# Attention output turned with picked columns, copied out by ScalarE, with rows and normalising on GpSimd

## The edit

The four transposes of the output (stationary operand: the copied output, 128 x 128; moving operand: the identity) become four plain float32 matmuls whose moving operand `pick` has 68 columns: those of the identity that hold data, 17 for each of four groups of rows. Their result has 272 columns and lies in one bank with the 128 columns of the transposed maxima. One ScalarE copy takes all 400 columns out of PSUM, negated. GpSimd then makes the high and low row from that copy and normalises the output; VectorE keeps the reciprocal, one step later. GpSimd's loop over the batches is written out. In the diff, hunks that only declare tiles and semaphores are cut.

```diff
+TURNED = 2 * NT * VC
+TCOLS = TURNED + P
...
@@ -313,6 +317,11 @@
             nc.gpsimd.affine_select(out=ident[:], in_=ident[:], compare_op=ALU.not_equal, fill=1.0, base=0,
                                     pattern=[[-1, P]], channel_multiplier=1).then_inc(ident_set, 1)
             nc.gpsimd.memset(v_st[:], 1.0).then_inc(consts_set, 1)
+
+            nc.gpsimd.memset(shared.pick[:], 0.0).then_inc(shared.pick_set, 1)
+            pool.wait_ge(shared.pick_set, 1)
+            nc.gpsimd.affine_select(out=shared.pick[:], in_=shared.pick[:], compare_op=ALU.not_equal, fill=1.0, base=0,
+                                    pattern=[[-32, 4], [-1, VC]], channel_multiplier=1).then_inc(shared.pick_set, 1)
             pool.wait_ge(b2_loaded, 16)
 
             def constant_rows(r):
...
+        ot = sb("turned", [P, TCOLS])
...
+        pick = shared.pick[:].rearrange("p g c -> p (g c)")
+        turned = ot[:, 0:TURNED].rearrange("p (n c) -> p n c", c=VC)
...
@@ -803,12 +817,35 @@
             for r in range(EARLY_PAIRS, UN):
                 nc.gpsimd.memset(ks[r][:].bitcast(F32), 1.0).then_inc(stacks_set, 1)
 
+            def rows(b, n):
+
+                wait(pool, turn_copied, b, 2 * UN, n + 1)
+                wait(pool, rows_placed[(n - 1) % 2], b, 64 * UN, 64 * ((n - 1) // 2 + 1))
+                cols = ot[0:2 * NT, TURNED:TCOLS]
+                nc.gpsimd.tensor_copy(mhi[:], cols).then_inc(row_hi_ready, 1)
+                wait(pool, row_hi_ready, b, 2 * UN, n + 1)
+                nc.gpsimd.tensor_tensor(mlo[:], cols, mhi[:].bitcast(F32), ALU.subtract).then_inc(row_lo_ready, 1)
+
+            def norm_o(b, n):
+
+                wait(pool, rec_ready, b, 2 * UN, n + 1)
+                wait(pool, y_added, b, 2 * UN, n)
+                nc.gpsimd.tensor_tensor(on[:], turned[:, :, 0:HD], rec[:].unsqueeze(2).broadcast_to([P, 2 * NT, HD]),
+                                        ALU.mult).then_inc(o_normed, 1)
+
+            for n in range(2):
+                rows(0, n)
+
             def body(b, first, last):
 
                 for g in range(2):
                     for j in range(UN):
-
-                        wait(pool, o_normed, b, 2 * UN, UN * g + j + 1)
+                        n = UN * g + j
+                        if not (last and n + 2 >= 2 * UN):
+                            rows(b, n + 2)
+                        norm_o(b, n)
+
+                        wait(pool, o_normed, b, 2 * UN, n + 1)
                         yv = Y[:, bass.ds(2 * at(b) + g, 1), :, j * 2 * HD:(j + 1) * 2 * HD].rearrange(
                             "p o (q t) c -> p t (o q) c", q=2)
                         nc.gpsimd.tensor_tensor(yv, yv, on[:].rearrange("p (t q a) c -> p t q (a c)", q=2, a=2),
@@ -818,7 +855,8 @@
                         "o (t p) c -> p (o t) c", p=P), Y[:, bass.ds(2 * at(b) + g, 1)].rearrange(
                         "p o t c -> p (o t) c")).then_inc(y_stored, 16)
 
-            looped(pool, B, {2 * UN}, body)
+            for b in range(B):
+                body(b, b == 0, b == B - 1)
             pool.wait_ge(y_stored, 16 * NIT)
 
         @block.scalar
@@ -832,13 +870,19 @@
                     nc.scalar.activation(pr[:, t % NP, s, :], sc[:, score_bank(j, 4 * t + s), :], ACT.Exp,
                                          scale=1.0 / D ** 0.5).then_inc(probs_ready, 1)
 
-            def row_hi(it, j):
-
-                waitp(act, cols_turned, it, j, 1, 1)
-                waitp(act, row_lo_ready, it, j, 1, 0)
-                wait(act, rows_placed[(j - 1) % 2], it, 32 * UN, 64 * ((j - 1) // 2 + 1))
-                nc.scalar.activation(mhi[:], mx[0:2 * NT, turn_side(j - 1), 1, 0:P], ACT.Copy,
-                                     scale=-1.0).then_inc(row_hi_ready, 1)
+            def copy_turned(it, j, cols, o):
+
+                begin, end = 0 if o else TURNED, TCOLS if cols else TURNED
+                rows = slice(0, P if o else 2 * NT)
+                if cols:
+                    waitp(act, cols_turned, it, j, 1, 2)
+                    waitp(act, row_lo_ready, it, j, 1, 1)
+                if o:
+                    waitp(act, o_turned, it, j, 1, 0)
+
+                waitp(act, o_normed, it, j, 1, -1)
+                nc.scalar.activation(ot[rows, begin:end], mx[rows, turn_side(j), 0, begin:end],
+                                     ACT.Copy, scale=-1.0).then_inc(turn_copied, 1)
 
             def copy_o(it, j):
 
@@ -846,7 +890,7 @@
                 waitp(act, o_turned, it, j, 1, 0)
                 nc.scalar.activation(osb[:], po[:], ACT.Copy).then_inc(o_copied, 1)
 
-            row_hi(0, 0)
+            copy_turned(0, -1, True, False)
 
             def body(it, first, last):
                 for j in range(UN):
@@ -855,11 +899,12 @@
 
                             copy_o(it, j - 1)
                         exps(it, j, t, range(4))
-                        if t == TURN and not (last and j == UN - 1):
-                            row_hi(it, j + 1)
+                        if t == TURN:
+                            copy_turned(it, j, not (last and j == UN - 1), not (first and j == 0))
 
             looped(act, NIT, {UN, UN * SLOTS, UN * STEPS, 32 * UN}, body)
             copy_o(NIT - 1, UN - 1)
+            copy_turned(NIT - 1, UN, False, True)
 
         @block.vector
         def _(dve):
@@ -881,31 +926,15 @@
                                         mpart[:, j % 2, :].rearrange("p (n k a) -> p a n k", k=2, a=2), AX_X,
                                         ALU.max).then_inc(cols_ready, 1)
 
-            def row_lo(it, j):
-                waitp(dve, row_hi_ready, it, j, 1, 1)
-                nc.vector.scalar_tensor_tensor(mlo[:], mx[0:2 * NT, turn_side(j - 1), 1, 0:P], -1.0,
-                                               mhi[:].bitcast(F32), ALU.mult,
-                                               ALU.subtract).then_inc(row_lo_ready, 1)
-
-            def turned(j):
-                return mx[:, turn_side(j + 1), 0, :].rearrange("p (n c) -> p n c", c=32)
-
             def reciprocal(it, j):
 
-                waitp(dve, o_turned, it, j, 1, 1)
-                nc.vector.reciprocal(rec[:], turned(j)[:, :, HD]).then_inc(rec_ready, 1)
-
-            def norm_o(it, j):
-                waitp(dve, rec_ready, it, j, 1, 1)
-                waitp(dve, y_added, it, j, 1, 0)
-                nc.vector.tensor_tensor(on[:], turned(j)[:, :, 0:HD],
-                                        rec[:].unsqueeze(2).broadcast_to([P, 2 * NT, HD]),
-                                        ALU.mult).then_inc(o_normed, 1)
+                waitp(dve, turn_copied, it, j, 1, 3)
+                waitp(dve, o_normed, it, j, 1, 0)
+                nc.vector.reciprocal(rec[:], turned[:, :, HD]).then_inc(rec_ready, 1)
 
             join(0, 0)
             maxima(0, 1, 0)
             maxima(0, 1, 1)
-            row_lo(0, 0)
             nc.vector.memset(po[:], 0.0).then_inc(out_zeroed, 1)
             for i in range(2, 2 * LEAD):
                 maxima(0, 1, i)
@@ -921,16 +950,11 @@
                         if maxing:
                             maxima(it, j + ahead, 2 * g)
                             maxima(it, j + ahead, 2 * g + 1)
-                        if t == TURN:
-                            if not (first and j == 0):
-                                reciprocal(it, j - 1)
-                                norm_o(it, j - 1)
-                            if more:
-                                row_lo(it, j + 1)
+                        if t == TURN + 1 and not (first and j == 0):
+                            reciprocal(it, j - 1)
 
             looped(dve, NIT, {UN, UN * TWOS}, body)
             reciprocal(NIT - 1, UN - 1)
-            norm_o(NIT - 1, UN - 1)
 
         @block.tensor
         def _(pe):
@@ -942,8 +966,7 @@
                     wait(pe, loaded[r], it, LOADS, LOADS * (j // UN + 1) - (EARLY_LOADS if r < EARLY_PAIRS else 0))
 
                 if i == 3:
-                    waitp(pe, row_lo_ready, it, j - 2, 1, 2)
-                    waitp(pe, o_normed, it, j - 2, 1, 0)
+                    waitp(pe, turn_copied, it, j - 2, 1, 2)
                 else:
                     waitp(pe, twos_taken, it, j, TWOS, i - TWOS + (0 if i == 2 else -1))
                 for a in (1, 0):
@@ -982,17 +1005,18 @@
             def turn_cols(it, j):
 
                 waitp(pe, cols_ready, it, j, 1, 1)
-                nc.tensor.transpose(mx[0:2 * NT, turn_side(j - 1), 1, 0:P], mcol[:],
+                nc.tensor.transpose(mx[0:2 * NT, turn_side(j - 1), 0, TURNED:TCOLS], mcol[:],
                                     ident[:]).then_inc(cols_turned, 1)
 
             def turn_o(it, j):
 
                 waitp(pe, o_copied, it, j, 1, 1)
                 for n in range(4):
-                    mm = nc.tensor.transpose(mx[:, turn_side(j + 1), 0, n * P:(n + 1) * P],
-                                             osb[:, n * P:(n + 1) * P], ident[:])
```

(10 more changed lines are left out.)

## What the kernel has to compute

```python
xn = layernorm(x)                                  # x: 8 x 1024 x 256, float32
q, k, v = (xn @ W.T).reshape(B, S, 16, 16)         # for Wq, Wk, Wv
energy = einsum('bqhd,bkhd->bhqk', q, k)
attn = softmax(energy / sqrt(256), axis=-1)
out = einsum('bhqk,bkhd->bqhd', attn, v).reshape(B, S, D)
h = relu(einsum('bsd,fd->bsf', xn, ternary(W1)) + b1)
result = x + out + (einsum('bsf,df->bsd', h, ternary(W2)) + b2)
```

## The kernel as it stood

| | before |
|---|---|
| time, median of 3 runs | 1792.96 us (1787.98 to 1795.4) |
| the profiled execution, time / span | 1785.88 / 1784.2 us |
| TensorE matmul, busy | 1731.8 us, 97% |
| VectorE, busy | 1544.6 us, 87% |
| ScalarE, busy | 1389.4 us, 78% |
| GpSimd, busy | 115.7 us, 6% |
| VectorE's reductions of the maxima, 1008 times | 1211.1 us, mean 1220 ns, idle before them 32.2 us (28.9 of it ended by TensorE's maxima) |
| ScalarE's copy of the output, 64 times | mean 603 ns |

### One profiled run, no edit

One profiled execution on the slowest core, in us unless ns is written; L12 is line 12 of the kernel. 1 busy time (PEld: TensorE's weight loads), 2 busy tenths in 40 slices (PEclk: granted clock), 3 DMA queues, 4 the chain that ended last, 5 costly groups with the idle time before them and its releaser, 6 DMA issues.

```text
span 1784.2 us, 42789 instructions
## 1 busy us (share of the span) xinstructions
PE 1731.8 (97%) x15044; PEld 844.1 (47%) x15044; DVE 1544.6 (87%) x1909; ACT 1389.4 (78%) x2618; POOL 115.7 (6%) x156
## 2 busy tenths in 40 slices
PE   6999999999999999999999999999999999999998
PEld 5889888885333333333333333333333333333333
DVE  7665566657999999999999999999999999999992
ACT  4655556542788888888888888888888888888887
POOL 2111101100000000000000000000000000000000
PEclk9999999999899999999999999999999999999999
DMA  4344443452211121211112121212121121212110
GB/s 151 115 126 131 141 132 115 121 155 67 64 44 55 44 64 53 57 56 43 55 48 65 48 57 43 55 43 64 53 58 55 44 55 47 62 52 57 44 35 13
DMA packets 79067, 124.49 MB, mean 70 GB/s; under 512 B 11488, under 2 KB 47712, under 8 KB 78944
## 3 DMA queue, kind: packets, MB, share of 16 engines
q1 hardware_dynamic: 76640, 114.21, 22.2%
q0 software_dynamic: 2304, 8.39, 1.6%
HBM read 70.65 MB, written 50.86 MB: 68 GB/s over the span
## 4 chain that ended last, share of the span: by engine, by line
PE 68%; ACT 4%; issue 2%; DVE 1%; ACTq 0%; POOL 0%
PE ps_out L976 30%; PE ps_scores L961 24%; PE ps_maxima L151 11%; ACT o_t L847 2%; ACT probs L832 2%; PE ps_maxima L992 2%; PE ps_maxima L985 1%; DVE max_halves L870 1%; ACTq L95 0%; POOL out L817 0%; POOL Y L814 0%; DVE o_norm L901 0%; DVE rec L896 0%; ACTq L100 0%; DVE max_cols L880 0%
## 5 line engine op out<-in xcount | busy, mean ns | idle before, releaser
L832 ACT ACTIVATE probs<-ps_scores 128x512 f32<-128x512 f32 x2048 | 1112.3, 596 | 175.0 <-PE ps_scores L961 135.4
L870 DVE TENSOR_REDUCE max_halves<-ps_maxima 128x2 f32<-128x1024 f32 x1008 | 1211.1, 1220 | 32.2 <-PE ps_maxima L151 28.9
L976 PE MATMUL ps_out<-probs,v_tile 128*17 128x256 f32 x8192 | 641.8, 385 | 18.9 <-ACT o_t L847 18.9
L961 PE MATMUL ps_scores<-q_stack,k_stack 50*128 50x512 f32 x2048 | 636.5, 473 | 0.0
L151 PE MATMUL ps_maxima<-k_stack,q_stack 48*128 48x512 f32 x2016 | 576.7, 430 | 4.6 <-DVE max_halves L870 2.8
L961 PEld LDWEIGHTS ps_scores<-q_stack,k_stack 50*128 50x128 f32 x2048 | 251.5, 185 | 421.2 <-ACT probs L832 379.2
L976 PEld LDWEIGHTS ps_out<-probs,v_tile 128*17 128x17 f32 x8192 | 138.3, 95 | 384.8 <-issue 207.2
L151 PEld LDWEIGHTS ps_maxima<-k_stack,q_stack 48*128 48x128 f32 x2016 | 243.5, 187 | 17.2 <-DVE max_halves L870 9.1
L374 ACT ACTIVATE hf<-psA,b1c 128x512 f32<-128x512 f32 x128 | 90.2, 705 | 130.9 <-PE psA L575 130.6
L814 POOL TENSOR_TENSOR Y<-Y,o_norm 128x256 f32 (+1 forms) x64 | 46.6, 727 | 1267.6 <-DVE o_norm L901 1267.6
L544 DVE TENSOR_TENSOR Y<-psA,Y 128x256 f32 (+1 forms) x64 | 24.2, 420 | 81.7 <-PE psA L652 81.7
(11 more groups left out here) (76 smaller groups left out, 913.4 us busy)
## 6 DMA issues: line engine op xcount, KB each, us to landing
qk_parts<-qk_st SPq DMA_DIRECT2D x128, 256.0 KB
q_stack<-qk_parts SPq DMA_DIRECT2D x128, 128.0 KB
k_stack<-qk_parts SPq DMA_DIRECT2D x128, 128.0 KB
v_pairs<-v_st SPq DMA_DIRECT2D x16, 544.0 KB, 7.0
v_tile<-v_pairs SPq DMA_DIRECT2D x64, 136.0 KB
xin<-x SPq DMA_DIRECT2D x16, 512.0 KB, 7.1
q_stack<-qk_parts SPq DMA_DIRECT2D x128, 64.0 KB
k_stack<-qk_parts SPq DMA_DIRECT2D x128, 64.0 KB
```

What stands on the lines that cost most here:

```text
L832: nc.scalar.activation(pr[:, t % NP, s, :], sc[:, score_bank(j, 4 * t + s), :], ACT.Exp, scale=1.0 / D ** 0.5).then_inc(probs_ready, 1)
L870: nc.vector.tensor_reduce(mpart[:, j % 2, 2 * i:2 * i + 2], mx[:, max_side(j, i), :, :], AX_X, ALU.max).then_inc(twos_taken, 1)
L961: nc.tensor.matmul(sc[:, score_bank(j, s), :], ks[r][rows, kt * P:(kt + 1) * P], qs[r][rows, qh * BANK:(qh + 1) * BANK], start=True, stop= ...
L976: mm = nc.tensor.matmul(po[32 * g:32 * g + VC, cols], vt[:, r, t, a * VC:(a + 1) * VC], pr[:, t % NP, 2 * qh + a, cols], start=(t == 0 and ...
```

## On the chip

The kernel now needs 0.98% more time.

| | before | after |
|---|---|---|
| time, median | 1791.03 us (1787.98 to 1795.4, 4 runs) | 1808.53 us (1806.81 to 1811.93, 4 runs) |
| ratio to before | | 1.0098, 95% interval 1.007 to 1.0126 |
| the profiled execution, time / span | 1785.88 / 1784.2 us | 1808.36 / 1806.5 us |
| TensorE matmul, busy | 1731.8 us | 1754.5 us |
| VectorE, busy | 1544.6 us | 1511.4 us |

The changed kernel is slower by 17.5 us of median. The two profiled executions differ by more, 22.3 us of span, since the one of before was among its fastest. The granted TensorE clock was between 0.990 and 0.994 of full speed in every profiled execution of this document, so the clock is behind none of the differences at a turn.

A forecast was written before the change was run, and what follows sets the result against it. The prediction took TensorE to bound the attention stage. To 1793 us before it added 6 us for the longer turn and 1 us in the sum for the end: 1800 us, 8 times in 10 within 1784 to 1822.

The forecast's parts named there:

- loads that don't hide: TensorE's turn of the output: weight loads not hidden behind the streams would add about 0.4 us a pair, 25 us.
- slower: Whole kernel: the outcome that the change makes it slower, chance 0.43.
- within 0.5%: Whole kernel: the outcome that its time stays within 0.5% of before, chance 0.42.
- TensorE bounds the attention stage: Attention stage: TensorE sets the pace, being 68% of the chain that ended last and busy for 97% of the span.
- VectorE's relief is worth nothing: VectorE loses the normalising and the low row, 0.69 us a pair; TensorE doesn't wait for it, so nothing was counted.
- half of VectorE's relief coming back: Rival: VectorE paces the pairs through banks it frees; 64 x 0.35 = 22 us return, giving 1771 us; faster had chance 0.15.
- The longer turn costs 0.1 us a pair: TensorE's turn of the output: if loads hide, streaming stays about equal and four more starts add 64 x 0.1 = 6 us.
- ScalarE's larger copy: ScalarE at the turn: copying 400 columns takes about 0.5 us, mostly inside 0.53 us of idle time before the next exponentials.
- GpSimd's high and low rows of the maxima: GpSimd after the turn: rows come perhaps 0.7 us later, hidden by three steps of 2.45 us before the next pair's scores.
- About 0.7 us more at the very end: End of the kernel: the extra copy and GpSimd's normalising add about 0.7 us.

## Looking back

### Why the prediction was right in direction and range, and where a step missed

The main cause of the measured slowdown is the float32 matmul that took the place of the transpose. Each of the four appears as two records, and each record loads 128 columns of weights (512 loads of 128 x 128 for 256 matmuls); one load starts 0.11 us behind the other whether 68 or 17 columns are streamed. The eight records took 0.84 us of the chain of waits at each turn of the output (once a pair; 0.80 us with 17 columns) where the four transposes took 0.44 us. With that substitution alone in the kernel before, it took 1806.7 us (ratio 1.0104); with all of the change except that substitution it took 1784.3 us (ratio 0.9981).

The number itself was not as good as the range makes it look. The prediction added 7 us to the time of before, and 17.5 us were measured. 1808.5 us lies within 1784 to 1822 because the range was wide enough for the case of loads that don't hide, while the 1800 us in its middle rested on the other case; and between "slower" (0.43) and "within 0.5%" (0.42) the prediction hardly chose.

Step by step:

- *TensorE bounds the attention stage, and VectorE's relief is worth nothing.* Held. VectorE was freed of the normalising and of the low row, its busy time fell by 33 us, and its idle time ahead of the reductions rose from 32.2 to 91.2 us, 87.1 of which TensorE's maxima ended. With the transposes put back and VectorE still relieved, the kernel was 0.19% (0.01% to 0.38%) faster than before, 3.4 us, against the 22 us that the prediction gave to half of VectorE's relief coming back; and of that, attention showed nothing (1321.1 us from its first product to its last, 1319.7 us before).
- *The longer turn costs 0.1 us a pair, 6 us in all, if the loads hide.* This is the term that was mis-sized. The eight full weight loads and eight streams for four were forecast, and the trace of after has them at the turn (eight loads of 128 x 128 from 1010.47, eight streams of 68 columns from 1010.58), but the likeliest case took the streams as what sets the pace. No run shows the 0.1 us for four more starts, an estimate that named no measured number. What the runs showed in its place is that the loads set the pace: the turn grew by 0.33 us a pair, 64 x 0.33 = 21 us. In the kernel before with only the matmuls put in (0.84 us, 1806.7 us), the stationary operand cut from 128 to 16 columns brought the turned output down to 0.58 us and the time to 1786.9 us, level with the 1788.0 us of the kernel before in the same experiments; the stream cut from 68 to 17 columns left them at 0.80 us and 1803.4 us (one run each). The prediction's other case, loads that don't hide, at 0.4 us a pair, was the true one: the turned output itself grew by 0.40 us.
- *The same case at 25 us in all.* Somewhat too much, because 0.08 us a turn comes back. In the kernel before, the maxima after the turn started at 1004.10, just behind the VectorE reduction that frees their bank (ended 1004.04); the longer turn covers that wait, and the maxima's piece of the chain falls from 0.32 to 0.24 us. So TensorE did wait for VectorE once a pair, for 0.08 us, which the prediction had at nothing; with the transposes put back the 0.32 us were there again, relief or not.
- *ScalarE's larger copy, 400 columns in about 0.5 us, is hidden.* Held: 504 ns on the mean of the 62 copies of 400 columns (494 ns with the shorter ones), and in the kernel after ScalarE's exponentials start 0.61 us behind the start of TensorE's scores (1011.52 to 1012.13), as before (1003.76 to 1004.38, 0.62 us).
- *GpSimd's high and low rows of the maxima come some 0.7 us later and still in time.* Held. The first DMA of a row is issued 2.64 us after the transposition of the maxima begins (1010.47 to 1013.11) where it was 1.84 us (1003.12 to 1004.96), 0.8 us later (the 0.7 us was an estimate that named no measured number), and no wait of TensorE in the trace of after is put down to the DMAs of the rows.
- *About 0.7 us more at the very end.* From the last scores to the end of the span it was 11.0 us (1773.2 to 1784.2) and is 12.1 us (1794.4 to 1806.5), 1.1 us more where 0.7 us were forecast, 0.45 us of which is the last turn's longer output (0.63 us in before, 1.08 us after, from the first record's start to the last one's end). The 0.7 us too was an estimate that named no measured number.

With 21 us in place of 6 the sum would have been 1793 + 21 + 1 = 1815 us; 1808.5 us were measured. Part of that gap is the 1793 us itself, the median of three runs: with the fourth it was 1791.0 us, and 13 later runs gave 1788.0 us, from which the same sum makes 1810 us. The time of before spreads from 1784.2 to 1795.4 us over all its runs, and the interval of the ratio, 1.007 to 1.0126, covers 12.5 to 22.6 us, so 21 us lies inside it.

### What to carry to other kernels

Compare the weight loads of a short matmul with its stream before shortening the stream: here the loads of 128 columns set the pace, and 17 streamed columns instead of 68 took 0.04 us off 0.84 us. The ordinary float32 matmul was no drop-in for the transpose of float32 here: 256 of them left 512 loads of the full 128 x 128 operand in the trace, where 256 transposes left 256, and 0.44 us became 0.84 us for less output. And the time taken off VectorE, whose waits ahead of its reductions ended nearly all on TensorE's maxima (28.9 of 32.2 us), came back as waiting: with the transposes kept, this idle time rose by 38 us (32.2 to 70.3), and the longer turn added another 21 us (to 91.2).

### What the runs showed of the hardware that had not been expected

- Weight loads of 128 columns of float32 followed one another at 0.11 us with 17 as with 68 streamed columns; with 16 columns of weights and 68 streamed, the records still needed 0.06 us from one to the next.
- A weight load of the ordinary float32 matmul lasted 192 ns by its record, that of the transpose of the same tile 141 ns, though each loaded 128 x 128 elements of the same tensor, and four transposes' loads were as far apart (0.47 us in all in the trace of before: (0.47 - 0.141) / 3 = 0.11 us).
- GpSimd normalised 128 x 256 elements from on-chip memory in 622 ns where VectorE took 425 ns from PSUM, and made the low row of 16 x 128 in 449 ns where VectorE took 268 ns.
